# A fused attention, expert and resampler kernel: second norm and router moved into the first attention, shared layer unrolled

## The diff under test

The attention's pipeline gets two more lateness levels, w and e. In step w, batch w's new x is normed (GpSimd makes the reciprocal root, VectorE applies it) and transposed on TensorE next to the x of batch n; one ScalarE copy evacuates both. In step e, GpSimd splits the transposed rows in bf16 parts. GpSimd also splits the shared layer's weights, half a quarter in each of eight steps. The logits are products at the pipeline's end. The block between attention and shared layer is gone: the choice of the expert stands at the start of the shared layer's block, the other routing steps stand between slices of its first two chunks, and the running count over batches is made of four shifted additions and products instead of sixteen additions. The normed rows for the scatter come from GpSimd. All four chunks of the shared layer are written out, and the 28 weight quarters are dealt to their slices anew.

```diff
+SHARED_LOADS = (3, 4, 8, 10)
+SHARED_SPLITS = tuple(range(5, 13))
...
-            for t in range(NB + 3):
-                yield tuple(t - late if 0 <= t - late < NB else None for late in range(4))
+            for t in range(NB + 5):
+                yield tuple(t - late if 0 <= t - late < NB else None for late in range(6))
...
+                    if b in SHARED_LOADS:
+                        q = SHARED_LOADS.index(b)
+                        wait(sp, s_whi, 2 * (q - 1))
+                        wait(sp, s_wlo, 2 * (q - 1))
+                        sp.dma_start(wst[:, q % 2], T["B_ws"][q]).then_inc(s_wsin[q % 2], 16)
...
+                def scale_x2(w):
+                    pool.wait_ge(s_mv2, w + 1)
+                    pool.tensor_scalar(vare2[:, w:w + 1], mv[:, w, 1:2], EPS, None, ALU.add).then_inc(s_ve2, 1)
+                    pool.wait_ge(s_ve2, w + 1)
+                    pool.tensor_tensor(rstd[:, w:w + 1], vare2[:, w:w + 1], C["half"][:, w:w + 1],
+                                       ALU.pow).then_inc(s_rstd2, 1)
+                def split_x2(e):
+                    pool.wait_ge(s_xT, e + 5)
+                    hi, lo = (C["xT2"][:, part, :, e * P:(e + 1) * P] for part in range(2))
+                    pool.tensor_copy(hi, turned_x2(e)).then_inc(s_xhi, 1)
+                    pool.wait_ge(s_xhi, e + 1)
+                    pool.tensor_tensor(lo, turned_x2(e), hi, ALU.subtract).then_inc(s_xlo, 1)
+                def split_shared(i):
+                    q, half = i // 2, QC // 2
+                    cols = slice(i % 2 * half, (i % 2 + 1) * half)
+                    hi, lo = (C["ws"][:, part, i * half:(i + 1) * half] for part in range(2))
+                    pool.wait_ge(s_wsin[q % 2], 16 * (q // 2 + 1))
+                    pool.tensor_copy(hi, wst[:, q % 2, cols]).then_inc(s_whi, 1)
+                    pool.wait_ge(s_whi, i + 1)
+                    pool.tensor_tensor(lo, wst[:, q % 2, cols], hi, ALU.subtract).then_inc(s_wlo, 1)
+                for n, b, a, z, w, e in steps():
                     if a is not None:
                         bias_x(a)
                     if z is not None:
                         spread_recips(z)
+                    if w is not None:
+                        scale_x2(w)
+                    if e is not None:
+                        split_x2(e)
+                    if b is not None and b in SHARED_SPLITS:
+                        split_shared(SHARED_SPLITS.index(b))
...
-                def x_turned(b):
-                    act.wait_ge(s_xTp, b + 1)
-                    wait(act, s_qp, b - 1)
-                    act.activation(flat(xnT[:, b % 2]), pKV[:, 0:D], ACT.Copy).then_inc(s_xT, 1)
+                def x_turned(b, e):
+                    act.wait_ge(s_xTp, (b if b is not None else e + 4) + 1)
+                    if b is not None:
+                        wait(act, s_qp, b - 1)
+                    if e is None:
+                        dst, src = xTs[:, NB + b % 2], pKV[:, D:2 * D]
+                    elif b is None:
+                        dst, src = xTs[:, e], pKV[:, 0:D]
+                    else:
+                        dst = xTs[:, e:NB + b % 2 + 1:NB + b % 2 - e]
+                        src = pKV[:].rearrange("p (a n) -> p a n", a=2)
+                    act.activation(dst, src, ACT.Copy).then_inc(s_xT, 1)
...
-                def turn_x(b):
-                    pe.wait_ge(s_xn, b + 1)
-                    wait(pe, s_kb, b)
-                    wait(pe, s_v, b)
-                    for k in range(KT):
-                        mm = pe.transpose(pKV[:, k * P:(k + 1) * P], xn[:, b % 2, k * P:(k + 1) * P], ident[:])
+                def turn_x(n, w):
+                    t = n if n is not None else w + 4
+                    wait(pe, s_kb, min(t, NB))
+                    wait(pe, s_v, min(t, NB))
+                    if t > NB:
+                        pe.wait_ge(s_xT, t)
+                    if n is not None:
+                        pe.wait_ge(s_xn, n + 1)
+                        for k in range(KT):
+                            mm = pe.transpose(pKV[:, D + k * P:D + (k + 1) * P], xn[:, n % 2, k * P:(k + 1) * P],
+                                              ident[:])
+                    if w is not None:
+                        pe.wait_ge(s_xn2, w + 1)
+                        for k in range(KT):
+                            mm = pe.transpose(pKV[:, k * P:(k + 1) * P], xn2[:, w % 2, k * P:(k + 1) * P], ident[:])
                     mm.then_inc(s_xTp, 1)
+                def logits(*js):
+                    for j in js:
+                        if j == 0:
+                            pe.wait_ge(s_r, 32)
+                            pe.wait_ge(s_E[0], NB)
+                        pe.wait_ge(s_xT, j + 5)
+                        for k in range(KT):
+                            mm = pe.matmul(psL[:, j * NE:(j + 1) * NE], turned_x2(j)[:, k], rw[:, k], start=(k == 0),
+                                           stop=(k == KT - 1))
+                        mm.then_inc(s_lgp, 1)
...
+                    if z == NB - 1:
+                        logits(*range(5, 10))
                     if z is not None:
                         values(z)
                     if a is not None:
                         turn_p(a, 0)
                         turn_p(a, 1)
+                    if z == NB - 2:
+                        logits(*range(0, 5))
+                    if z == NB - 1:
+                        logits(10, 11)
                     if z is not None:
                         result(z)
                     if b is not None:
                         turn_q(b, 0)
-                    if n is not None:
-                        turn_x(n)
+                    if z == NB - 1:
+                        logits(12, 13)
+                    if e == NB - 2:
+                        logits(14)
+                    if e == NB - 1:
+                        logits(15)
+                    if n is not None or w is not None:
+                        turn_x(n, w)
...
+                def norm_x2(w):
+                    dve.wait_ge(s_rstd2, w + 1)
+                    if w >= 2:
+                        dve.wait_ge(s_xTp, w + 3)
+                    dve.tensor_scalar(xn2[:, w % 2], xres[:, w], mv[:, w, 0:1], rstd[:, w:w + 1], ALU.subtract,
+                                      ALU.mult).then_inc(s_xn2, 1)
...
+                    dve.bn_aggr(mv[:, z], bstats[:, z]).then_inc(s_mv2, 1)
...
+                    if w is not None:
+                        norm_x2(w)
...
+                dve.wait_ge(s_lgp, NB)
+                dve.tensor_tensor(C["lg"][:], psL[:, 0:NB * NE].rearrange("p (b e) -> p b e", b=NB),
+                                  rb[:].unsqueeze(1).broadcast_to([P, NB, NE]), ALU.add).then_inc(s_lg, 1)
...
-                rotate(act, NB, evac, evac, lambda j, u: None)
...
-                rotate(pe, NB, turn, step, lambda j, u: logits(j - 1, 1 - u))
...
-                rotate(dve, NB, norm, step, lambda j, u: low(j - 1, 1 - u))
...
-                for b in range(NB):
-                    link(dve.tensor_tensor(run[:, b + 1], run[:, b], total[:, b], ALU.add))
...
+        PER_CHUNK = ((0, 0, 1, 1, 1, 1), (1, 1, 1, 1, 1, 1), (2, 1, 2, 1, 2, 1), (2, 1, 2, 1, 2, 1))
...
+                for q in range(4 * NE):
+                    wait(sp, s_hi, q - 1)
+                    wait(sp, s_lo, q - 1)
+                    sp.dma_start(stage[:, q % 2], T["B_we"][q]).then_inc(s_w[q % 2], 16)
...
+                for j in range(NB):
+                    pool.tensor_scalar(spare[:, j], xres[:, j], mv[:, j, 0:1], rstd[:, j:j + 1], ALU.subtract,
+                                       ALU.mult).then_inc(s_xn, 1)
...
+                pool.wait_ge(s_xn, NB)
                 pool.wait_ge(C["s_zeroed"], 16 * NT)
+                pool.wait_ge(s_pos, 1)
...
+                def counts():
+                    pe.wait_ge(s_k2, 1)
+                    pe.wait_ge(s_hot, 5)
+                    pe.matmul(bank[1][:, 0:NB * NE], below[:], flat(one[:]), start=True, stop=False)
+                    pe.matmul(bank[1][:, 0:NB * NE], ones[:], flat(hot[0][:, ZB - 1:ZB - 1 + NB]), start=False,
+                              stop=True).then_inc(s_cum, 1)
+                    pe.matmul(bank[3][:, 0:NE], ones[:], hot[0][:, ZB + NB - 1], start=True, stop=True).then_inc(s_cum, 1)
...
-                rounds(pe, body)
+                body(0)
+                counts()
+                for c in range(1, NCH):
+                    body(c)
...
+                def running():
+                    src, at = one, 0
+                    for i in range(4):
+                        n, dst = 2 ** i, hot[1 - i % 2]
+                        dve.wait_ge(s_hot, i + 1)
+                        if i == 0:
+                            dve.tensor_copy(dst[:, ZB:ZB + 1], one[:, 0:1])
+                            ins = dve.tensor_tensor(dst[:, ZB + 1:], one[:, 1:], one[:, 0:NB - 1], ALU.add)
+                        else:
```

(120 more changed lines are left out.)

301 lines of the change are left out of this document (99 added, 202 removed).

## The program it belongs to

```python
x = x + tanh(g_xattn[0]) * L0_xattn(layernorm(x), ctx, ...)   # first attention
h = layernorm(x)                                              # second norm
shared = swiglu(h, sw1, sw2, sw3)                             # 256 -> 704 -> 256
probs = sigmoid(clip(h @ router_w.T + routing_bias, -50, 50))
p, sel = top_k(probs, 1)                                      # one of 7 experts for each token
switched = sum over e of where(sel == e, p, 0) * swiglu(h, ew1[e], ew2[e], ew3[e])
total = clip(0.5 + p + 1e-8, 0.5, 2.0)
x = x + tanh(g_ffn[0]) * (0.5 / total * shared + switched / total)
```

## Baseline

| what | before |
| --- | --- |
| median of 3 runs | 1070.22 us |
| profiled execution, its own time | 1061.41 us |
| its span in the trace | 1059.5 us |
| mean granted TensorE clock | 0.945 |

### Its profile

One profiled execution on the slowest core, in us unless ns is written; L12 is line 12 of the kernel. 1 busy time (PEld: TensorE's weight loads), 2 busy tenths in 40 slices (PEclk: granted clock), 3 DMA queues, 4 the chain that ended last, 5 costly groups with the idle time before them and its releaser, 6 DMA issues. The chain is left out here.

```text
span 1059.5 us, 24732 instructions
## 1 busy us (share of the span) xinstructions
PE 921.8 (87%) x8845; PEld 671.4 (63%) x8889; DVE 662.8 (63%) x1347; ACT 660.3 (62%) x1861; POOL 397.7 (38%) x430
## 2 busy tenths in 40 slices
PE   3899999947479987999993999999999999999856
PEld 1577777737245545777762677777777777777632
DVE  4656666537766663444432677777777777766765
ACT  1888888844244452444431787777777777777713
POOL 4544455422430000000003455556555555555520
PEclk9999999985699998999995999999999999999989
DMA  9100000011263432222103000000000000000002
GB/s 320 34 11 12 11 17 11 2 53 42 72 220 127 126 127 70 81 81 81 41 26 114 6 7 6 7 7 6 7 7 6 7 2 2 2 2 2 1 6 80
DMA packets 22960, 48.89 MB, mean 46 GB/s; under 512 B 3520, under 2 KB 14272, under 8 KB 22592
## 3 DMA queue, kind: packets, MB, share of 16 engines
q1 hardware_dynamic: 20160, 38.97, 11.2%
q0 software_dynamic: 2688, 8.39, 2.3%
HBM read 37.39 MB, written 9.96 MB: 45 GB/s over the span
## 5 line engine op out<-in xcount | busy, mean ns | idle before, releaser
L1664 POOL TENSOR_TENSOR CE<-CE,Crs 128x1024 f32<-128x1024 f32 x64 | 123.4, 1927 | 122.3 <-DVE Crs L1925 122.3
L1738 PE MATMUL CpP<-Ckv,wide 128*128 128x256 bf16 (+1 forms) x1536 | 141.8, 249 | 3.4 <-POOL Ckv L1654 3.4
L1738 PEld LDWEIGHTS CpP<-Ckv,wide 128*128 128x128 bf16 x1536 | 119.5, 99 | 21.1 <-POOL Ckv L1654 4.0
L1570 ACT ACTIVATE CE<-CpS,Clow 128x256 f32<-128x256 f32 x256 | 118.0, 487 | 0.8 <-DVE Clow L1921 0.8
L1930 DVE TENSOR_TENSOR CPT<-CpP,CPT 128x512 bf16<-128x512 f32 x128 | 85.5, 679 | 32.4 <-ACT CPT L1577 32.1
L1577 ACT ACTIVATE CPT<-CpP 128x512 bf16<-128x512 f32 x128 | 75.2, 602 | 25.4 <-PE CpP L1783 22.3
L1658 POOL TENSOR_TENSOR CkT<-Cwhole,CkT 128x512 bf16<-128x512 f32 x64 | 74.6, 1166 | 43.4 <-ACT CkT L1558 43.4
L334 ACT ACTIVATE AE<-ApS,Alow 128x128 f32<-128x128 f32 x256 | 89.8, 388 | 0.0
L1738 PE MATMUL CpP<-wide,Ckv 128*128 128x512 bf16 x353 | 86.6, 380 | 3.6 <-ACT Cwhole L1553 2.2
L1317 PE MATMUL Bbank<-Bwe,Bxh 128*128 x528 | 84.0, 317 | 1.0 <-DVE Bxh L1365 1.0
L1142 PE MATMUL Bbank<-wide 128*128 128x512 bf16 (+1 forms) x277 | 69.2, 400 | 13.6 <-PEq L847 13.0
(11 more groups left out here) (252 smaller groups left out, 2048.9 us busy)
## 6 DMA issues: line engine op xcount, KB each, us to landing
Bstage<-in_B_we SPq DMA_DIRECT2D x28, 544.0 KB, 3.6
Bstage<-in_C_w POOLq DMA_DIRECT2D x8, 512.0 KB, 4.1
slots<-zero SPq DMA_DIRECT2D x22, 128.0 KB, 5.4
Bxs<-slots SPq DMA_DIRECT2D x22, 128.0 KB, 2.2
results<-Bysb SPq DMA_DIRECT2D x22, 128.0 KB, 1.7
Bstage<-in_B_ws SPq DMA_DIRECT2D x4, 544.0 KB, 4.2
xres<-in_x SPq DMA_DIRECT2D x4, 512.0 KB, 7.6
AcT<-in_ctxT SPq DMA_DIRECT2D x16, 128.0 KB, 2.0
```

The costliest lines, as they stand in the source:

```text
L1570: ins = act.activation(E[:, g, s], pS[g % 2][:, s], ACT.Exp, bias=low[:, g, s:s + 1], scale=-1.0, accum_out=sums[:, g, s:s + 1])
L1664: pool.tensor_tensor(E[:, g], E[:, g], rs[:, g].unsqueeze(2).broadcast_to([P, 4, NK]), ALU.mult).then_inc(s_En, 1)
L1738: mm = pe.matmul(out, lhs(a, k), rhs(c, k), start=(i == 0), stop=(i == 3 * KT - 1))
```

## Forecast, written ahead of the run

It took TensorE as nearly full in the attention, then norm loop and VectorE chain as setting the pace. 41 - 7 + 3 = 37 us off 1070.2, plus some clock gain, gave about 1030 us, range 1012 to 1047.

## Timing with the edit

The kernel now needs 3.1% less time.

The changed kernel takes 1039.07 us (median of four runs, 1031.25 to 1040.92) against 1072.32 us before: a ratio of 0.969, 95% interval 0.962 to 0.977. The profiled execution after took 1038.35 us, close to its median. That of before, with 1061.41 us, was shorter than all four timed runs (1063.34 to 1074.44), so the two spans lie 22.9 us apart where the medians lie 33 us apart; in which stage the other 10 us lie, no trace shows. All ratios compare fast runs; one run of the kernel before, of 2118.28 us, was slow and is left out of the last two.

The account below looks back on a forecast made before the run.

Parts of the forecast that it names:

- 41 us gained in that gap: Between last output product and first shared product: loop and chain leave the path, 56.5 us fall to 15, 41 gained.
- 7 lost in the attention: Attention: two more transposes, a wider ScalarE copy and a VectorE norm cost 0.5 us over some 14 steps, 7 lost.
- 3 gained in the shared layer: Shared layer: without weight splits at its start the first chunk resembles the others; 116.5 us become 114, 3 gained.
- a clock that need not climb again: TensorE, at half clock in the page's slice of the gap, need not climb again: some gain more, no separate size.
- the counting between chunks: Shared layer: counting between chunks, with the last two chunks' weight quarters, gives back part of the first chunk's gain.
- GpSimd's new work: Attention: x split, power and half a weight quarter, near 5 us a step, should just fit 6.4 us waits for keys.
- the strongest way to slower: Attention: GpSimd's 5 us delay the keys' rotation, 60 us over some 13 steps, about 1090 us; chance of slower 0.04.
- the last logits in the gap: Between attention and shared layer: last logits follow the last batch's norm, transpose, evacuation and split, within the 15 us left.
- the nine quarters in each of the last two chunks: Shared layer: nine weight quarters in each of the last two chunks, with the counting, give back part of the gain.

Follow-up runs that it names:

- The six other kernels: The changed kernel in six variants: five undo or add one thing, the sixth joins two; medians from 1030.84 to 1051.87 us.

## Review

### Why the prediction was right, and where it was not

The prediction was 1030 us, in a range of 1012 to 1047; the kernel takes 1039.07, in place of 1072.32 us. The direction and the main mechanism held: the loop of norm and logits and the routing chain left the path between attention and shared layer. The sum was 41 us gained in that gap, 7 lost in the attention and 3 gained in the shared layer, and some gain more from a clock that need not climb again. What the traces show is 46.9 gained, 10.8 lost and 9.2 lost, and nothing from the clock: the first 23 products of the shared layer take 6.55 us, and 6.45 before. That the total came near is in part luck. Up to the end of the shared layer the traces show 26.9 us gained in place of 37, and 22.9 in the whole kernel; the 33 us of the medians are 10 more than the traces show, as the profiled run of before was a short one.

- **The gap.** The prediction left 15 us of 56.5; 9.6 remain. This is the main cause of the outcome: from the last scores to the first shared product 26.7 us pass in place of 67.8. A little over half of these 41.2 us comes from moving work beside other work. With the norm, its transposes and the logits put back behind the attention, 11.1 us are lost again; with the routing put ahead of the shared layer and TensorE held until the tokens' slots stand, 10.9; with both, 22.2 us. Some of it comes back in the shared layer: at the first expert product 9.8, 5.0 and 14.9 us of it are left, and with both put back the kernel takes 1051.87 us, 17 us more by the ratio and 12.8 by the medians. The other 19.0 us are there without either, and the traces account for 17.9 of them. The statistics come batch by batch and no longer between the stages (7.2 us from the last output product to the first transpose: 10.0 before, 2.8 with the norm behind). The loop is shorter (5.7 us), and so is the routing chain (17.5 to 12.5 us from the first choice to the last step), where four shifted additions stand in place of sixteen single ones. But 5.5 of these 10.7 us go with three VectorE operations that took 2.33, 2.20 and 2.07 us before, beside GpSimd's subtractions for the shared layer's weights, and 0.41, 0.27 and 0.41 us without them; the change moved these subtractions into the attention. These shares are read from the traces and were not isolated one by one.
- **The routing between the slices.** The prediction took the chain off the path and priced only the counting between chunks, as part of a small loss. With the whole chain ahead of the first slice, and TensorE free to work beside it, the kernel took 1034.98 us, no more. With TensorE held as well it took 1043.51 us, with intervals that overlap, and its first expert product came 4.0 us later. So what seems to help is that TensorE may start before the chain is done; spreading the steps over the slices adds nothing that was measured.
- **The attention.** The prediction added 0.5 us to each of 14 steps, since TensorE is nearly full there. The steps did not grow: 12.13 us before and after. TensorE's busy time, 153 of 160 us before, was no measure of its room: each step held 0.33 us of idle weight loads ahead of the keys' transposes, and the two new transposes, 0.22 us, fit there. The Trainium skill, in Perfetto Trace Analysis, section Identifying the Most-Contended Engine, calls busy matmul time a poor measure of how close TensorE is to its peak, and the share of weight loads, beside that of peak flops, a better one. By that rule there was room, and the trace agrees: weight loads were busy for 116.6 of these 160 us, 73%. GpSimd's new work fitted, as forecast, and the strongest way to slower did not come about. It was 3.7 us in a full step and not 5 (power and its addition 0.8, split 0.40 and 0.67, half a weight quarter 0.64 and 1.22); of the 6.4 us of waiting for keys a step, 2.6 are left on average. The end of the attention still came 10.8 us later, for two reasons that the prediction did not have. The first is 5.1 us of half clock early on, which some runs of the same attention show and others do not: with the old dealing of the weight quarters, which leaves the attention as it is, the last scores started at 214.68 us, and at 213.98 before. The second is 5.7 us in the last steps, where the logits of 16 batches stand among the last products (the prediction had the last logits in the gap) and the clock falls (0.83 from 219 to 238.2 us); with the logits put behind, these steps took 11.4 us as before, in place of 17.1. So without the early stretch the attention costs 5.7 us, near the 7 of the forecast, but in another place and by luck.
- **The shared layer: the step that failed.** The prediction took 114 us, with the nine quarters in each of the last two chunks as a small loss. The layer took 125.7 in place of 116.5 us. Rows of the kernel before pointed at the price: its two chunks with two double slices took 32.4 and 31.3 us, those with one quarter a slice 25.9 and 26.8, and the prediction took 28.0 for each of the last three. In or right behind a slice with two weight quarters, ScalarE stands at a load, since two staging buffers let that load start only when the quarter two before it is split; the next activation comes late, TensorE waits up to 4.2 us and its clock is 0.92 and 0.89 in the two chunks. With a third buffer and nothing else changed the two chunks fell from 35.2 us each to 29.3 and 31.3, and the kernel took 1030.84 us, by chance the figure forecast. What is left above 26.8 us is not the wait for loads. The Trainium skill's DMA: Bandwidth & Descriptors, section Rules for kernel authors, says to issue a transfer early and wait for it late; the trace agrees, with 10.3 us of waits for loads in the two chunks that become 0.2.

What stays open: why the clock halves early in some runs, and the 4.0 us in later stages; neither was tried. Of the 4.0 us, 3.6 lie ahead of the resampler's first product, which waits 18.4 us in place of 14.9: GpSimd's first operation there (the variance of the new norm) starts 3.5 us after the statistics that it reads, and 0.1 us after them before. The six other kernels show the same wait, of 18.2 to 18.9 us.

### What to carry to other kernels

When a serial stretch is taken off the path, see first how much of it is form: 19 of the 41 us stayed gained with both overlaps undone, through statistics taken as batches finish, a shorter chain, and GpSimd's splits that no longer run beside it. For an engine that looks full, look for its idle rows in one step before pricing added work by busy time. And when work is dealt anew to slices that run in order, price the loads behind it: in this kernel a double portion with two buffers stopped the engine that the next slice waits for, and a third buffer ended that wait.

### What the runs showed of the hardware

- TensorE can be busy for all of a stretch and still be at half clock. From 40 to 48 us after, it was busy for 8.0 of 8.0 us at a granted clock of 0.50, the lower of its two levels (1.2 and 2.4 GHz), after a wait of 2.3 us and short pieces between 33 and 40 us; in the kernel before a wait of 2.2 us at the same place left it at 1.00. In the loop of transposes and logits behind the attention it was busy for 20.97 of 22.1 us, at 0.52. Busy time in the rows did not tell the clock.
- GpSimd's power has a large fixed part: one column took 569 ns, four took 1037 ns in the kernel before, so four single calls cost about twice one call of four.
- VectorE can be slow beside GpSimd: in the kernel before, three of its operations took 2.07 to 2.33 us while GpSimd made f32 subtractions to bf16 of 1088 columns (4.47 us for two), and 0.27 to 0.41 us without them. No run tests the cause.
